# Opening of the second FFN: group 1 normalised directly behind group 0, the first low half on DVE, group 1 turned behind the first w1 product

**Profiler page.** How to read it: one execution, slowest core, us unless ns; L and a number is a source line. 1 busy time by engine, 2 the same in 40 slices (tenths; PEclk the granted TensorE clock), 3 DMA queues, 4 the chain that set the end, 5 groups by cost and what they waited for, 6 DMA issues and landing times.

```text
span 435.7 us, 18133 instructions
## 1 busy us (share of the span) xinstructions
PE 352.1 (81%) x7344; PEld 289.2 (66%) x7344; DVE 391.7 (90%) x563; ACT 264.1 (61%) x642; POOL 179.6 (41%) x218
## 2 busy tenths in 40 slices
PE   1887798685979889798897988978889788964993
PEld 1665665563868668686686866867768677931683
DVE  8879888359999999999999999999999999919595
ACT  1687364336666666666666666666666666703990
POOL 7445747448322505325053250532505325024562
PEclk9999899989999999999999999999999999986798
DMA  7005257574121322213222132131322440200002
GB/s 218 1 2 173 70 157 225 134 206 111 37 79 26 87 66 46 77 26 82 63 41 78 21 86 64 39 79 27 80 63 39 85 75 14 68 3 2 0 26 72
DMA packets 58853, 31.01 MB, mean 71 GB/s; under 512 B 35470, under 2 KB 57454, under 8 KB 58702
## 3 DMA queue, kind: packets, MB, share of 16 engines
q1 hardware_dynamic: 57470, 29.18, 26.0%
q0 software_dynamic: 672, 0.49, 0.7%
q10 hardware_dynamic: 672, 0.80, 0.6%
HBM read 19.44 MB, written 10.88 MB: 70 GB/s over the span
## 4 chain that ended last, share of the span: by engine, by line
DVE 57%; issue 20%; PE 9%; ACT 5%; POOL 4%; DMA 2%; SPq 1%; DVEq 1%; POOLq 0%; ACTq 0%
DVE pT L981 28%; DVE negmax L967 20%; PE pair L1082 2%; DVE xh L788 2%; PE pair L1040 1%; ACT v_rep L671 1%; DVE sqsum L900 1%; ACT v_rep L683 1%; DVE x L914 1%; DMA qs_scratch<-pT 1%; POOL grs L519 1%; DVE stat L778 1%; DVE pT L948 1%; ACT pT L653 1%; PE pair L1063 1%
## 5 line engine op out<-in xcount | busy, mean ns | idle before, releaser
L719 ACT ACTIVATE probs<-pair,negmax 128x512 f32<-128x512 f32 x256 | 173.9, 684 | 103.6 <-DVE negmax L967 103.6
L981 DVE STREAM_TRANSPOSE pT<-probs 128x1024 f32<-128x1024 f32 x128 | 156.8, 1225 | 0.4 <-ACT probs L719 0.4
L967 DVE TENSOR_REDUCE negmax<-pair 128x2 f32<-128x1024 f32 x128 | 151.8, 1186 | 5.4 <-PE pair L1201 5.4
L1184 PE MATMUL pair<-stage_k,stage_c 128*32 128x512 f16 x1024 | 114.4, 395 | 33.9 <-ACT probs L719 30.9
L582 POOL TENSOR_TENSOR xh<-rowsum,xh 128x16 f32<-128x16 f32 x16 | 46.5, 2904 | 172.9 <-ACT probs L719 172.9
L1190 PE MATMUL pair<-stage_z,stage_q 128*32 128x512 f16 x1024 | 111.2, 381 | 0.0
L1201 PE MATMUL pair<-stage_z,stage_q 128*32 128x446 f16 (+58 forms) x1024 | 101.5, 280 | 0.0
L1196 PE MATMUL pair<-stage_z,stage_q 128*32 128x488 f16 (+55 forms) x1024 | 98.2, 275 | 0.0
L1225 PE MATMUL pair<-pT,v_diag 128*32 128x128 f32 (+1 forms) x2176 | 91.0, 270 | 0.0
L1184 PEld LDWEIGHTS pair<-stage_k,stage_c 128*32 128x32 f16 x1024 | 51.2, 140 | 47.7 <-ACT probs L719 37.3
L1225 PEld LDWEIGHTS pair<-pT,v_diag 128*32 128x32 f32 x2176 | 70.1, 113 | 2.0 <-issue 0.2
(11 more groups left out here) (116 smaller groups left out, 368.0 us busy)
## 6 DMA issues: line engine op xcount, KB each, us to landing
stage_z<-z_scratch SPq DMA_DIRECT2D x16, 254.0 KB
stage_q<-qs_scratch SPq DMA_DIRECT2D x116, 24.0 KB
qs_scratch<-pT SPq DMA_DIRECT2D x9, 256.0 KB, 2.6
stage_z<-z_scratch SPq DMA_DIRECT2D x16, 128.0 KB
kc_scratch<-pT SPq DMA_DIRECT2D x8, 256.0 KB, 4.1
stage_z<-z_scratch SPq DMA_DIRECT2D x16, 127.5 KB
stage_c<-qc_scratch SPq DMA_DIRECT2D x61, 32.0 KB
stage_k<-kc_scratch SPq DMA_DIRECT2D x15, 128.0 KB
```

The source lines that it names most:

```text
L719: nc.scalar.activation(probs[:, q % 6, :], score_pair(q // 2)[:, q % 2, :], ACT.Exp, bias=negmax[:, q % 8:q % 8 + 1], accum_out=rowsum[:, ...
L967: nc.vector.tensor_reduce(negmax[:, 2 * n % 8:2 * n % 8 + 2], score_pair(n)[:, :, :], AX.X, ALU.max, negate=True).then_inc(max_ready, 1)
L981: nc.vector.transpose(pT[:, par, 2 * n:2 * n + 2, :].rearrange("p a s -> p (a s)"), probs[:, 2 * n % 6:2 * n % 6 + 2, :].rearrange("p a s ...
L1184: mm(bank[32 * j:32 * j + 32, :], all_rows[:, 32 * j:32 * j + 32], stage_k[:, par, :], start=True, stop=False, skip_group_check=True)
```

**Old kernel.**

- measured time, median of 3: 437.73 us
- time of the profiled execution: 437.5 us
- span of its profile: 435.7 us
- busy: PE, DVE, ACT, POOL: 352.1, 391.7, 264.1, 179.6 us
- share of the second FFN from the first attention add (390.93 us): the last 44.8 us
- DVE's xhats of group 0, of group 1 (start, us): 394.48, 1.08; 397.26, 2.15
- DVE's attention adds, groups 0 to 3 (start): 390.93, 392.72, 395.48, 399.34
- POOL's low halves, groups 0 to 3 (start): 397.66, 403.03, 407.60, 412.77
- ACT's evacuation of group 1 (start, after the first Gelu): 401.52
- output tile, 8 matmuls at half clock, at full clock: 1.85, 1.05 us

**Computes.**

```
x = x + 0.5 * ffn(layernorm(x))
x = x + attention(layernorm(x))
x = x + 0.5 * ffn(layernorm(x))      # the opening of this one is changed

def ffn(x):                          # 128 -> 512 -> 128, ternary weights
    h = layer_norm(x, ln1_g, ln1_b)
    h = einsum('bsd,hd->bsh', h, ternary_quant(w1)) + b1
    h = gelu(h, approximate=False)
    h = layer_norm(h, ln2_g, ln2_b)
    return einsum('bsh,dh->bsd', h, ternary_quant(w2)) + b2
```

**Patch.** DVE adds the attention and takes the statistics of groups 0 and 1, then writes the xhats of both, waits for ACT's evacuation of group 0 and makes that group's low half itself, with a semaphore of its own, `first_low`; groups 2 and 3 are added behind that. POOL no longer makes this low half, so its count `xT_low` is one lower for the second FFN. PE starts the high half of product 0 once xT_high is there, waits for `first_low` only ahead of the low half, and turns group 1 in step 0, behind that product.

```diff
--- before.py
+++ after.py
@@ -190,6 +190,7 @@
                                           "gmean", "gmean_sq", "gvar", "gvar_eps", "grstd", "ffn",
                                           "x_const", "x_new")}
               for f in range(2)]
+        first_low = sem("first_low")
         pos_mm = sem("pos_mm")
         pos_f = sem("pos_f")
         pos_split = sem("pos_split")
@@ -614,7 +615,6 @@
             pool.wait_ge(v_diag_ready, 4 * H)
             ln_rstd(2, 0)
             ln_rstd(2, 1)
-            ln_low(2, 0)
             ln_rstd(2, 2)
             ln_low(2, 1)
             ln_rstd(2, 3)
@@ -1005,12 +1005,18 @@
             dve.wait_ge(av_ready, H)
             nc.vector.tensor_tensor(o_sb[:, 1, :], ps[5][:, 0:128], o_raw[:, 1, 128:256], ALU.mult)\
                 .then_inc(o_norm_last, 1)
-            for b in range(B):
+            for b in range(2):
                 add_attention(b)
                 ln_stats(2, b)
-                if b:
-                    ln_xhats(2, b - 1)
-            ln_xhats(2, B - 1)
+            ln_xhats(2, 0)
+            ln_xhats(2, 1)
+            dve.wait_ge(ln[2]["xT"], 2)
+            nc.vector.tensor_tensor(xT_low[:, 0:S], xT[:, 0:S], xT_high[:, 0:S], ALU.subtract).then_inc(first_low, 1)
+            for b in range(2, B):
+                add_attention(b)
+                ln_stats(2, b)
+            for b in range(2, B):
+                ln_xhats(2, b)
             ffn(1)
 
 
@@ -1055,12 +1061,17 @@
                 for n in range(STEPS[f]):
                     g, c = divmod(n, HC)
                     if n < NT:
-                        pe.wait_ge(ln[2 * f]["xT_low"], g + 1)
+                        if f == 1 and n == 0:
+                            pe.wait_ge(ln[2]["xT"], 1)
+                        elif f == 0 or g:
+                            pe.wait_ge(ln[2 * f]["xT_low"], g + 1 - f)
                         if n >= 2:
                             pe.wait_ge(s["gelu"], n - 1)
                         k = slice(c * 128, (c + 1) * 128)
                         tokens = slice(g * 512, (g + 1) * 512)
                         mm(ps[n % 2], w1T[:, k], xT_high[:, tokens], start=True, stop=False)
+                        if f == 1 and n == 0:
+                            pe.wait_ge(first_low, 1)
                         mm(ps[n % 2], w1T[:, k], xT_low[:, tokens], start=False, stop=True).then_inc(s["hid"], 1)
                     t = n - 5
                     if 0 <= t < NT:
@@ -1086,7 +1097,7 @@
                         mean_squares(s, (n - 8) // 4)
                     if n == 1 and f == 0:
                         turn_weights(1, ps[3])
-                    if n in TURN_STEPS[f] and (f == 0 or n):
+                    if n in TURN_STEPS[f]:
                         for t in range(4):
                             ln_turn(2 * f, 4 * TURN_STEPS[f][n] + t)
                     if f == 1:
@@ -1284,8 +1295,6 @@
                 direct(H - 1, b).then_inc(wo_mm, 1)
             for t in range(4):
                 ln_turn(2, t)
-            for t in range(4):
-                ln_turn(2, 4 + t)
             ffn(1)
```

**Outcome.** The edit hardly moved the run time (-0.49%).

The changed kernel takes 435.15 us, the median of 12 runs (433.28 to 436.74). The kernel before, run 12 times beside it, takes 437.04 us (436.62 to 439.41). The ratio is 0.9951 with a 95% interval of 0.9929 to 0.9973, so the change saves about 2 us (1.2 to 3.1).

What follows compares the result with a forecast made beforehand. No engine was taken as full in the opening; ACT then works almost without a gap, and its path gains 1.2 us, partly given back. Sum: 437.73 - 0.8 to 1.2, about 436.7 us, range 435.7 to 437.9.

Steps and rivals of the forecast that it cites:

- The first product waited because group 1 had to be turned first: Opening of the second FFN: the first w1 product starts only at 399.74, PE's order putting group 1's turning before it.
- the evacuation of group 0 didn't move: Opening of the second FFN: nothing moves up to ACT's evacuation of group 0, which ends at 397.58.
- the low half on DVE took 0.69 us: Group 0's low half on DVE should cost 0.69 us, like the same subtraction at L908, ending near 398.35.
- the first Gelu came 1.83 us earlier: Second FFN: product 0's second half ends near 399.0 and the first Gelu starts about 1.7 us earlier.
- groups 2 and 3 were added late at no cost: Groups 2 and 3 are normalised from about 402.1, before their transposes are wanted; their late attention is off the path.
- group 1's four transposes, about 1.25 at the half clock: Behind the first product, about 1.25 us; evacuation of group 1 then starts at about 400.3 instead of 401.52, 1.2 gained.
- part of this is given back: Of the 1.2 us gained on ACT's path, the last evacuation keeps about 0.8 if the clock rises at the same moment.
- one of its two cases: Clock rising between 408 and 409 as before: last evacuation gains about 0.8; the other case, an earlier rise, keeps 1.2.
- the base: Time of the whole kernel before the change, 437.73 us, from which the forecast subtracted 0.8 to 1.2.

Runs made afterwards that it cites:

- run 12: Not a label but a count ("run 12 times"): the kernel before, unchanged, run 12 times beside the changed kernel; median 437.04 us (436.62 to 439.41).

**Why the prediction was wrong.**

The prediction was 436.7 us with a range from 435.7 to 437.9, a gain of 0.8 to 1.2 us, and most of its chance on "within 0.3%". Measured were 435.15 us against 437.04, about 2 us (ratio 0.9951, interval 0.9929 to 0.9973): faster by more than 0.3%, and outside the range.

Below, "behind the add" means behind the start of the first attention add of the same trace, and "the last updates" are the last group of updates of x (L914).

**The main cause of the gain** is that group 1's transposes no longer stand ahead of the first w1 product and that this product gets its low half sooner, so ACT's queue starts 1.66 us earlier, and all that follows it shifts along. The evacuation of group 1 starts 8.93 us behind the add instead of 10.59, and the last updates at 39.38 instead of 41.02, 1.64 us earlier. In six of the seven kernels traced beside the one of before (the changed kernel is one of the six) the two gains agree to 0.02 us:

| kernel | gain at the evacuation of group 1, us | gain at the last updates, us | median us |
|---|---|---|---|
| the whole change | 1.66 | 1.64 | 435.15 |
| DVE's order alone: both groups normalised before group 2 is added | 0.91 | 0.90 | 435.68 |
| PE's part alone: product 0 starts with its high half, group 1 is turned behind it | 1.16 | 1.14 | 435.66 |
| the whole change, but POOL makes the first low half | 1.16 | 1.15 | 435.79 |
| the kernel before, PE kept busy so that its clock never fell | 0.72 | 0.71 | 436.22 |
| the whole change, but group 1 turned ahead of the product and POOL held back | 1.85 | 1.83 | 435.01 |

The seventh, with group 1 turned ahead of the product and POOL not held, had a collision of DVE and POOL behind that point: it gained 1.83 us at the evacuation and 0.97 at the last updates.

Of the 1.64 us, 1.15 come from taking the transposes of group 1 out of the way of the first product; PE's part alone gets 1.14 of it, DVE's order alone 0.90. The remaining 0.49 are the low half on DVE (0.69 us instead of POOL's 1.15), added last; with DVE's old order it was not run. The measured 1.9 us between the medians is 0.25 more, inside the interval. A difference of 1.05 us between the two profiles ahead of the changed code shows how far single executions can lie apart.

**What held.** The first product waited because group 1 had to be turned first; the evacuation of group 0 didn't move (5.87 us behind the add, 5.88 before); the low half on DVE took 0.69 us, as its sister at L908; the first Gelu came 1.83 us earlier (forecast 1.7); groups 2 and 3 were added late at no cost.

**The step that failed first: "group 1's four transposes, about 1.25 at the half clock".** The forecast put them whole behind the first product and ahead of ACT's evacuation of group 1. That 1.25 was read from the transposes of group 0, the first of which starts before DVE has written the other xhats (four xhats, 1.08 us): a duration paced by another engine. With all xhats at hand they took 1.06 us, and 0.2 of those ran under the end of the product, so they added 0.87 us to the chain, 0.38 less than forecast. The Gelu ahead of them came about 0.1 us earlier than forecast. ACT gained 1.66 us, not 1.2. A row for four transposes with their xhats ready stood in the trace of the kernel before:

```profile
404.58 1.06 PE L1040 MATMUL pair<-ident,xh 128*128 128x128 f32 x4
```

**The second: "part of this is given back".** In one of its two cases the forecast had the granted clock rise at the same moment as before, so that the first output tile and part of the second still ran at 1.2 GHz, and took 0.4 us off the gain for it. The clock came back 11.0 us behind the add instead of 17.8, and nothing was given back: 1.66 us at the evacuation of group 1, 1.64 at that of group 3. In a kernel that turned group 1 ahead of the product and held POOL's low half of group 2 back until the last xhat, the clock rose at 14.8 us and nothing was lost either: the last updates started at 39.19. In the kernel before, the first output tile did run at half clock (1.85 us instead of 1.05), and yet it took 30.43 us from the evacuation of group 1 to the last updates, against 30.44 with the clock never down: the tile was not what ACT waited for. Whether a rise as late as 17.8 would cost something behind the new order was not run, and what made the clock rise earlier stays open.

Nor did the clock bring the gain. It fell to 1.2 GHz about 4.2 us behind the add, after PE had waited 3.9 us for the first xhat, in the kernels before and after alike, and in the changed kernel it came back only at 11.0 us, when the 1.66 us had been won at 8.93. With PE fed with useless matmuls in its pauses the clock never fell; that was worth 0.71 us to the kernel before, all of it up to the evacuation of group 1. The clock changed PE's durations on both sides of that point (a product's matmul takes 0.63 or 0.38 us), but only ahead of it did that reach the last updates.

**The third: the base.** The sum was taken from 437.73 us, the median of three runs. Twelve runs give 437.04. That is 0.69 us of the 1.55 us between forecast and result. Laid around 437.04, the same range would have reached down to 435.0 and held the result; the gain itself, 1.9 us against a forecast of 0.8 to 1.2, would still have been missed by the first two steps.

**What the prediction did not see.** Before the change DVE's xhats of group 1 took 2.15 us, where four xhats alone take 1.1:

```profile
397.26 2.15 DVE L788 TENSOR_SCALAR xh<-x,mv,rs 128x128 f32<-128x128 f32 x4
...
397.66 1.15 POOL L494 TENSOR_TENSOR v_rep<-xT,v_rep 128x512 f16<-128x512 f32 x1 [1.72 <-ACT xT L643]
```

The second of them, from 397.65 on, lasted 1.24 us instead of 0.32, as long as POOL's low half of group 0 ran. The product started 0.9 us after that low half had ended. In the new order of DVE the same xhats take 1.11 us, being over before a low half starts.

**What to carry to other kernels.**

Find the engine whose queue the rest of the kernel follows, and forecast the gain as what the first piece of its nearly gapless stretch gains; check that the same figure comes back at a later piece. Take the duration of a block of instructions from a row in which its inputs were ready, not from one in which another engine fed it piece by piece, and let it overlap with the pipelined instruction in front. Where DVE and POOL work side by side, a small shift can decide which of them is held up: here 0.17 us turned an xhat of 0.33 us into one of 1.2. So look at both orders when a change shifts one of them; and for an expected gain of 1 us, widen the range by the drift of the base from run to run.

**What the runs showed of the hardware that was not expected.**

A DVE xhat of 128x128 float32 takes 0.33 us alone and 1.29 us when it starts 0.06 us behind a POOL tensor_tensor of 1.26 us (at 403.17 and 403.23 with group 1 turned first): it ends 0.1 us behind POOL's instruction. Where the xhat started first, by 0.1 us in the changed kernel, it kept its 0.33 us, and POOL's low half took 1.81 us instead of 1.16. That is 0.65 us more, and the xhat ended only 0.2 us after POOL had started; DVE's sum of squares ran beside it as well (405.02 to 405.70), and the runs don't separate the two. The Trainium skill, "SBUF — State Buffer", section "Who interferes with whom", bears on this: DVE's tensor_scalar can enter a mode in which it needs the pair of ports shared with GpSimd, and "Whoever issues first gets the shared pair for the whole instruction". The trace agrees for the xhat that started second, with 1.29 against 0.33 us. What it meant here: evacuating group 1 0.17 us earlier made the kernel's stretch 0.67 us longer (40.05 against 39.38), and a wait added on POOL took 0.86 us off it (39.19).
